# A graph network layer with a software pipeline over five stages: the order of each engine's work inside a period is changed

### Which function is being tuned?

```python
def _mlp(emb, w1, w2):
    h = jax.nn.relu(emb @ w1 / jnp.sqrt(jnp.float32(w1.shape[0])))
    return h @ w2 / jnp.sqrt(jnp.float32(w2.shape[0]))
r = edge_vec / jnp.linalg.norm(edge_vec, axis=1, keepdims=True)
sh1 = SQRT3 * r
xs, xd = (x[edge_src], x[edge_dst])
s1 = jnp.concatenate([xs[:, :8], xd[:, :8]], axis=1)
v1 = jnp.concatenate([xs[:, 8:].reshape(E, 8, 3), xd[:, 8:].reshape(E, 8, 3)], axis=1)
w = _mlp(emb, fc1_w1, fc1_w2)          # split into Wss, Wvv, Wsv, Wvs, each [E, 16, 8]
vdot1 = jnp.einsum('euk,ek->eu', v1, sh1) / SQRT3
s_t = a1 * (jnp.einsum('eu,euw->ew', s1, Wss) + jnp.einsum('eu,euw->ew', vdot1, Wvv))
v_t = a1 * (jnp.einsum('eu,euw->ew', s1, Wsv)[:, :, None] * sh1[:, None, :] + jnp.einsum('euk,euw->ewk', v1, Wvs))
w2 = _mlp(emb, fc2_w1, fc2_w2)         # split into Ass, Avv, Bss, Bvv, Csv, Cvs, each [E, 8, 8]
vdot2 = jnp.einsum('euk,ek->eu', v_t, sh1) / SQRT3
scal = a2 * (jnp.einsum('eu,euw->ew', s_t, Ass) + jnp.einsum('eu,euw->ew', vdot2, Avv))
gates = a2 * (jnp.einsum('eu,euw->ew', s_t, Bss) + jnp.einsum('eu,euw->ew', vdot2, Bvv))
vecs = a2 * (jnp.einsum('eu,euw->ew', s_t, Csv)[:, :, None] * sh1[:, None, :] + jnp.einsum('euk,euw->ewk', v_t, Cvs))
edge_out = jnp.concatenate([jnp.tanh(scal), (vecs * jnp.tanh(gates)[:, :, None]).reshape(E, 24)], axis=1)
edge_out = edge_out * norm[:, None]
out = _layernorm(x + jax.ops.segment_sum(edge_out, edge_dst, num_segments=num_nodes))
```

### Which lines change?

The tiles and the arithmetic stay. In PSUM the vector sums turned back (`vs`) move from bank `p1` to bank `p3`, beside `r_near` and `q_near`, and the scalar sums turned back (`st_ps`) move to the end of `p1`. TensorE: the weights of kind 1 are filled and the scalar sums turned back one iteration later, behind the out sums; the vector sums are turned back behind the scalar sums and the scatter. VectorE: the dots of VT with the directions come an iteration later, between the products of block `two`; the first step of VT waits for the vector sums too. ScalarE: the scalar sums are brought back early in the next iteration; `hot_rows` moves behind `vector_sums_out`. GpSimd: the last addition of the dots moves up to behind the second gather, the directions down; the wait for VectorE's vector products ahead of the third gather is replaced by one for its dot products ahead of the sixth.

```diff
--- before.py
+++ after.py
@@ -201,11 +201,11 @@
         p3 = ctx.enter_context(nc.psum_tensor("p3", [P, 512], F32))
         hid_ps = ph[:, 0:G * 2 * H].rearrange("p (t h) -> p t h", h=2 * H)
         xd_ps = ph[:, G * 2 * H:G * 2 * H + G * F].rearrange("p (t f) -> p t f", f=F)
-        vs_ps = p1[:, 0:3 * G * C]
+        vs_ps = p3[:, 0:3 * G * C]
         vs = vs_ps.rearrange("p (k t w) -> p k t w", k=3, t=G)
-        r_near = p3[:, 0:2 * 3 * G].rearrange("p (a t k) -> p a t k", a=2, k=3)
-        q_near = p3[:, 2 * 3 * G:2 * 3 * G + 3 * G * C].rearrange("p (k t w) -> p k t w", k=3, t=G)
-        st_ps = p1[:, 3 * G * C:4 * G * C]
+        q_near = p3[:, 3 * G * C:6 * G * C].rearrange("p (k t w) -> p k t w", k=3, t=G)
+        r_near = p3[:, 6 * G * C:6 * G * C + 6 * G].rearrange("p (a t k) -> p a t k", a=2, k=3)
+        st_ps = p1[:, 7 * G * C:8 * G * C]
         osum_ps = p1[:, 0:4 * G * C]
         th_ps = p1[:, 4 * G * C:6 * G * C]
         scat_ps = p1[0:F, 6 * G * C:6 * G * C + WINDOW]
@@ -675,29 +675,29 @@
                         along_rest(two)
                     if zero is not None:
                         gathers(zero, 0, (1,))
-                    if one is not None and i != -1:
-                        directions(one)
-                    if two is not None:
-                        pool.wait_ge(pv_done, two.n(2, 1))
-                        pool.sem_inc(gathers_begun, 1)
+                    if two is not None:
+                        along_last(two)
                     if zero is not None:
                         gathers(zero, 0, (2,))
                     if three_on is not None:
                         emb_less_first(three_on)
+                    if one is not None and i != -1:
+                        directions(one)
                     if zero is not None:
                         gathers(zero, 0, (3,))
-                    if two is not None:
-                        along_last(two)
                     if four is not None:
                         messages_scalar(four, windows, more)
                     if zero is not None:
                         gathers(zero, 0, (4,))
                         hid_less_first(zero)
-                        gathers(zero, 0, (5,))
+                    if two is not None:
+                        pool.wait_ge(psv_done, two.n(1, 1))
+                        pool.sem_inc(gathers_begun, 1)
+                    if zero is not None:
+                        gathers(zero, 0, (5, 6))
                     if three_on is not None:
                         emb_less_second(three_on)
                     if zero is not None:
-                        gathers(zero, 0, (6,))
                         hid_less_second(zero)
                         gathers(zero, 0, (7,))
                         if is_general:
@@ -897,13 +897,13 @@
                         turning = None
                     if three_on is not None:
                         emb_first(three_on)
+                    if four is not None:
+                        out_sums_out(four)
+                    if three is not None:
+                        scalar_sums_back(three)
                     if turning is not None:
                         row_shifts(turning)
                         off_rows(turning)
-                    if four is not None:
-                        out_sums_out(four)
-                    if turning is not None:
-                        hot_rows(turning)
                     if four is not None:
                         four_sums_back(four)
                     if zero is not None:
@@ -911,12 +911,14 @@
                         hidden_first(zero)
                     if one is not None:
                         rows_laid_out(one, is_general, (1, 0))
+                    if three_on is not None:
+                        emb_second(three_on)
                     if zero is not None:
                         hidden_second(zero)
                     if two is not None:
                         vector_sums_out(two)
-                    if three_on is not None:
-                        emb_second(three_on)
+                    if turning is not None:
+                        hot_rows(turning)
                     if two is not None:
                         scalar_sums_out(two)
                     if three is not None:
@@ -925,8 +927,6 @@
                             if not three.is_last():
                                 one_hot(three)
                         gate_sums_out(three)
-                    if two is not None:
-                        scalar_sums_back(two)
 
                     if i in (0, 1):
                         act.wait_ge(s_norm2, 1)
@@ -1013,9 +1013,9 @@
             def vector_sums_turned(a):
 
                 pe.wait_ge(vs_t_out, a.n(1, 1))
-                wait(pe, th_out, a.n(1, -1))
-                wait(pe, osum_out, a.n(1, -1))
-                wait(pe, vt_done, a.n())
+                pe.wait_ge(r_moved, a.n(1, 1))
+                wait(pe, msg_done, a.n(2, -2))
+                wait(pe, vtr_done, a.n())
                 nc.tensor.transpose(vs_ps[:, 0:P], vs_t[:, 0, :], identity[:, :])
                 nc.tensor.matmul(vs_ps[:, P:P + P // 2], vs_t[:, 1, :], halves[:, :], start=True, stop=True
                                  ).then_inc(vs_back, 1)
@@ -1031,7 +1031,6 @@
 
             def scalar_sums_turned(a, before):
                 pe.wait_ge(st_t_out, a.n(1, 1))
-                pe.wait_ge(vt_done, a.n(1, 1))
                 if before is not None:
                     pe.wait_ge(acc_done, before)
                 nc.tensor.matmul(st_ps, st_t[:, :], halves[:, :], start=True, stop=True).then_inc(st_back, 1)
@@ -1062,7 +1061,6 @@
                 pe.wait_ge(gates_t_out, a.n(1, 1))
                 pe.wait_ge(osum_t_out, a.n(1, 1))
                 pe.wait_ge(st_out, a.upto(1, 2))
-                pe.wait_ge(vt_done, a.upto(1, 2))
                 wait(pe, acc_done, a.n(windows, more))
                 wait(pe, th_out, a.n())
                 wait(pe, osum_out, a.n())
@@ -1076,12 +1074,10 @@
                     mm = nc.tensor.matmul(scat_ps, msg[:, t, 0:F], hot[:, par, t, :], start=(t == 0), stop=(t == G - 1))
                 mm.then_inc(scat_mm, 1)
 
-            def scatter(a, beside, is_general):
+            def scatter(a, is_general):
                 pe.wait_ge(msg_done, a.n(2, 2))
                 pe.wait_ge(th_out, a.n(1, 1))
                 pe.wait_ge(osum_out, a.n(1, 1))
-                if beside is not None:
-                    pe.wait_ge(vt_done, beside.n(1, 1))
                 if not is_general:
                     pe.wait_ge(hot_done, a.n(1, 1))
                     wait(pe, acc_done, a.n())
@@ -1097,9 +1093,17 @@
                 windows, more = (NW, 1) if is_general else (1, 0)
 
                 def body(at, i):
-                    zero, one, two, three, four = (stage(at, by, i) for by in (2, 1, 0, -1, -2))
+                    zero, one, two, three, four, five = (stage(at, by, i) for by in (2, 1, 0, -1, -2, -3))
                     if four is not None:
                         out_sums(four)
+                    if two is not None:
+                        if four is not None:
+                            pe.wait_ge(po_done, four.n(2, 2))
+                        elif three is not None:
+                            pe.wait_ge(pc_done, three.n(1, 1))
+                        fill(two, 1, at.par)
+                    if three is not None:
+                        scalar_sums_turned(three, None if five is None else five.n(windows, windows + more))
                     if zero is not None:
                         hidden(zero, is_general)
                     if one is not None and not is_general:
@@ -1127,8 +1131,11 @@
                             pe.wait_ge(po_done, three.n(2))
                         fill(three, 5, at.par)
                     if two is not None:
+                        scalar_sums(two)
+                    if four is not None:
+                        scatter(four, is_general)
+                    if two is not None:
                         vector_sums_turned(two)
-                        scalar_sums(two)
                     if three is not None:
                         pe.wait_ge(pge_done, three.n(1, 1))
                         fill(three, 6, at.par)
@@ -1138,18 +1145,9 @@
                         elif two is not None:
                             pe.wait_ge(psv_done, two.n(1, 1))
                         fill(one, 0, 1 - at.par)
-                    if four is not None:
-                        scatter(four, two, is_general)
                     if three is not None:
                         gate_sums(three, two)
-                    if one is not None:
-                        if three is not None:
-                            pe.wait_ge(po_done, three.n(2, 2))
-                        elif two is not None:
-                            pe.wait_ge(pc_done, two.n(1, 1))
-                        fill(one, 1, 1 - at.par)
```

(38 more changed lines are left out.)

### What did one profiled run look like?

How to read it: one execution, slowest core, us unless ns; L and a number is a source line. 1 busy time by engine, 2 the same in 40 slices (tenths; PEclk the granted TensorE clock), 3 DMA queues, 4 the chain that set the end, 5 groups by cost and what they waited for, 6 DMA issues and landing times.

```text
span 6483.9 us, 218586 instructions
## 1 busy us (share of the span) xinstructions
PE 5771.6 (89%) x67802; PEld 5497.6 (85%) x67802; DVE 5997.8 (93%) x7727; ACT 4046.7 (62%) x12100; POOL 5025.8 (78%) x6871
## 2 busy tenths in 40 slices
PE   2999999999999999999999999999999999999997
PEld 2888888888888888888888888888888888888886
DVE  5999999999999999999999999999999999999998
ACT  3666666666666666666666666666666666666663
POOL 4877777877777778777777787777777777787773
PEclk9999999999999999999999999999999999999998
DMA  4444344444444444444444444444434444444442
GB/s 128 86 89 88 86 87 90 86 91 86 87 90 86 87 90 86 89 88 86 88 89 86 89 88 87 90 85 87 90 86 87 90 86 88 89 86 90 86 87 53
DMA packets 1671528, 569.93 MB, mean 88 GB/s; under 512 B 1535556, under 2 KB 1619493, under 8 KB 1670946
## 3 DMA queue, kind: packets, MB, share of 16 engines
q1 hardware_dynamic: 1568321, 516.43, 36.6%
q0 software_dynamic: 103168, 53.03, 4.8%
HBM read 302.19 MB, written 7.26 MB: 48 GB/s over the span
## 4 chain that ended last, share of the span: by engine, by line
PE 85%; issue 10%; POOL 2%; DVE 2%; ACT 1%; DMA 0%; DVEq 0%; ACTq 0%; another core or an unknown queue 0%; POOLq 0%; SPq 0%
PE p L990 48%; PE pw L985 20%; PE p L1076 5%; PE ph L973 3%; PE ph L962 3%; PE p L1019 2%; PE p L1037 1%; PE p L1071 1%; PE p L1069 1%; PE p L1020 1%; POOL nodes L650 1%; POOL hid_rest L639 0%; DVE inv L1416 0%; POOL S L619 0%; ACT vs_t L800 0%
## 5 line engine op out<-in xcount | busy, mean ns | idle before, releaser
L650 POOL DMA_INDIRECT nodes<-x_rows,idx x3224 | 3124.0, 969 | 1135.1 <-DVE prods L1241 417.1
L990 PE MATMUL p<-identity,prods 128*128 128x128 f32 x29016 | 3534.1, 274 | 4.5 <-ACT gates_t L817 0.7
L990 PEld LDWEIGHTS p<-identity,prods 128*128 128x128 f32 x29016 | 3199.4, 143 | 30.4 <-issue 8.4
L985 PE MATMUL pw<-w_stack,hid_t 128*128 128x128 bf16 x22568 | 1688.0, 220 | 165.6 <-issue 134.0
L985 PEld LDWEIGHTS pw<-w_stack,hid_t 128*128 128x128 bf16 x22568 | 1399.0, 98 | 278.6 <-issue 229.7
L1283 DVE TENSOR_TENSOR prods<-pw,M 128x1024 f32<-128x1024 f32 x806 | 976.4, 1211 | 0.0
L1241 DVE TENSOR_TENSOR prods<-pw,V 128x2048 f32<-128x2048 f32 x403 | 914.3, 2269 | 9.4 <-ACT acc L934 6.2
L846 ACT ACTIVATE off_hot<-node_iota,off_base 128x42 f32<-128x42 f32 x3216 | 752.4, 317 | 13.0
L1260 DVE TENSOR_TENSOR prods<-pw,S 128x1024 f32<-128x1024 f32 x403 | 493.3, 1224 | 271.6 <-remote 247.9
L1293 DVE TENSOR_TENSOR prods<-pw,VT 128x1536 f32<-128x1536 f32 x403 | 705.6, 1751 | 3.1 <-PE pw L985 0.7
L805 ACT ACTIVATE st_t<-p 128x128 f32<-128x128 f32 x403 | 111.8, 278 | 869.0 <-PE p L990 869.0
(11 more groups left out here) (130 smaller groups left out, 7892.7 us busy)
## 6 DMA issues: line engine op xcount, KB each, us to landing
dstb<-in_dst SPq DMA_DIRECT2D x403, 504.0 KB
nodes<-x_rows,idx POOLq DMA_INDIRECT x3224
emb_stack<-emb_parts SPq DMA_DIRECT2D x2418, 20.0 KB
emb<-in_emb_t SPq DMA_DIRECT2D x403, 40.0 KB
hid_t<-hid_parts SPq DMA_TRANSPOSE x806
idx<-in_src SPq DMA_DIRECT2D x403, 4.0 KB
xw<-x SPq DMA_DIRECT2D x403, 7.9 KB
vecs<-in_vec SPq DMA_DIRECT2D x403, 12.0 KB
```

The lines of the kernel that those rows point to most:

```text
L650: nc.gpsimd.indirect_dma_start(nodes[:, p, t, side, :], None, x_rows, bass.IndirectOffsetOnAxis(ap=idx[:, p, side, t:t + 1], axis=0)).then ...
L985: mm = nc.tensor.matmul(pw[:, slot, t, :], hid_t[:, layer, a.par, t, :], w2_stack[:, lo:lo + W], start=True, stop=True)
L990: return nc.tensor.matmul(out, column, identity[:, :], start=first, stop=last, is_transpose=True)
```

### How long did it take before?

| | |
|---|---|
| measured, median of 3 | 6456.14 us |
| the profiled execution | 6485.79 us, its span 6483.9 us |
| mean granted TensorE clock | 0.995 |
| busy: TensorE, weight loads | 5771.6 us (89%), 5497.6 us (85%) |
| busy: VectorE | 5997.8 us (93%) |
| busy: ScalarE | 4046.7 us (62%) |
| busy: GpSimd | 5025.8 us (78%) |
| chain of waits that ended last | TensorE 85%, issue 10%, GpSimd 2%, VectorE 2% |
| VectorE, cross products L1260 | 403 times, 1224 ns; 271.6 us idle ahead |
| VectorE, dot products L1268 | 403 times, 1220 ns; 122.0 us idle ahead |
| TensorE, vector sums turned back L1019 | 403 times; 367.9 us idle ahead |

### What was predicted before the run?

The prediction took VectorE to set the pace, with 0.86 us a period of waits ahead of its cross and dot products. Removing about 0.5 us, 403 times, takes 200 us from 6456, giving 6256 us, range 6110 to 6420.

### Faster or slower?

Change in run time: +0.84%.

The changed kernel takes 6512.38 us, the median of 9 runs (6496.27 to 6518.45), against 6455.52 us, the median of 10 runs of the kernel before (6444.17 to 6466.92). The ratio is 1.0084 (95%: 1.0074 to 1.0094): it is slower by 0.84%, or 57 us. The forecast was 6256 us with a range up to 6420 us, and slower had a chance of 0.15.

What follows compares the result with a forecast made beforehand.

Steps and rivals of the forecast that it cites:

- VectorE sets the pace: Steady stretch: VectorE busy 1874.17 of 2000 us, period about 15.64 us; TensorE not far behind at 1822.54 us.
- the front waits shrink: Waits ahead of cross products (L1260) and dot products (L1268), together 0.86 us a period: about 0.5 us goes.
- The sum: Whole kernel: about 0.5 of 0.86 us a period removed, 403 times, 200 us: 6456 - 200 = 6256 us.
- the rival: At VT: late vector sums make a new 1.3 us wait against 0.86 removed, giving 6633 us; slower had chance 0.15.
- the likeliest case: Whole kernel: 6256 us, with about 0.5 us a period saved; faster had chance 0.80.
- no work is added: Whole kernel: the change neither adds nor removes work, so only waits enter the forecast.
- The lag ahead of the cross products: At L1260: unexplained late start after 1.62 us idle; 0.3 to 0.7 us hidden in each such period, rest kept.
- only changes its order: TensorE ahead of the cross products' fill (L1260): its work there is reordered only; no size given.

### Why was the prediction wrong?

**The main cause.** The change takes 0.52 us a period out of VectorE's waits ahead of its products, and the same time comes back at the end of the period: the time is 0.84% longer, and 1.42% in a second comparison. Two things together cause it. TensorE turns the vector sums back only behind the scalar sums and the scatter, and GpSimd's new order goes with late signals from TensorE early in the period. With both put right the kernel took 6379.06 us, 100 us less than the changed one beside it and as much as the kernel before; with either alone it gained nothing.

**What was forecast.** VectorE sets the pace; it stood still 0.86 us a period ahead of the cross and dot products; 0.5 us of that was to go, 200 us in 403 periods. The alternative, put at 0.15: the vector sums, turned back behind the scalar sums and the scatter, reach VectorE late and make a new wait ahead of VT. VT holds the first layer's vectors, which VectorE makes in two steps (L1313, L1319) ahead of the out products.

**VectorE sets the pace, and the front waits shrink: right.** VectorE is busy 93% in both profiles, and what it loses ahead of the scalar, cross and dot products, against instructions that nothing holds, went from 1.06 to 0.54 us a period, 0.52 us. The wait of the dot products for GpSimd's last addition is gone, as forecast.

**The sum: wrong, it had no term for the tail.** That is the step that failed. The new order moves the waits of VectorE from the front of the period to its tail. It stands 0.15 us ahead of the window add, 0.33 ahead of VT and 0.19 between VT's two steps, 0.66 us together, where it had stood 0.02. The forecast named this wait as the rival, with 1.3 us, but gave it a low chance and left it out of the likeliest case; half of that size is enough. 0.52 us at the front and 0.12 between the two steps of the messages' vectors (L1336, L1341) are gained, 0.64 more is lost at the tail, and the loss of VectorE is 1.20 us a period before and after. A third of the tail was never in any sum: "no work is added" held for the instructions but not for their spacing. A gate product had stood between VT's two steps, where one needs the other's result; side by side the second starts 0.46 us after the first, which itself takes 0.35, and 0.19 us are lost in each of 403 periods, 77 us. The steps of the messages' vectors, which stood side by side before and no longer do, give 0.12 us of it back.

**The tail is real, but it isn't a price that can be taken off by itself.** With the vector sums turned back ahead of the scatter, and the window added behind VT, the tail fell to 0.19 us, and the time stayed (6482.61 against 6478.94 us on one chip). With ScalarE's copy of the vector sums moved forward the tail fell to 0.25, the ratio to before stayed too (1.0128 against 1.0142). In both most of the time came back ahead of the scalar and cross products, where VectorE stands for TensorE's fills (0.94 and 0.84 us where it was 0.54).

With GpSimd's order and wait of before put back alone, the waits ahead of the products are gone altogether, but the tail grew to 1.42 us and the kernel took 1.0277 of the time before. The traces show why the first gain is worth nothing there. Counted from the start of the vector products, VT starts at 12.71 us in the changed kernel and at 12.73 us with GpSimd's order put back: it follows ScalarE's copy of the vector sums, the scalar sums, the scatter and the sums turned back, and the copy begins at 8.96 and at 8.87 us. ScalarE comes to it late in both, but what it waits for last is different. In the changed kernel it is the out sums, whose signal comes late; from there on it works with hardly a pause up to the copy. With GpSimd's order put back it stands again just ahead of the copy, for GpSimd's subtraction in the hidden layer, a wait that the changed kernel doesn't have (ScalarE's waits, 1000 to 6000 us, in the one and in the other):

```profile
ACT osum_t L822 <- PE p L990: 977.5, 305, 3.6
```

```profile
ACT hid_parts L794 <- POOL hid_rest L639: 300.8, 315, 1.1
```

This is read from the traces; no run takes one of these waits of ScalarE away by itself. With both edits, GpSimd's old order and the vector sums ahead of the scatter, VT started at 12.29 us. The kernel took 6379.06 us, 100 us (1.5%) less than the changed kernel on the same chip; VectorE lost 0.65 us ahead of the products and 0.27 at the tail, and the period was 15.39 us. So the main cause of the outcome is a pair: TensorE hands VT's input over late, and with GpSimd's new order TensorE's early sums and fills reach the others late. Each hides behind the other: with the first removed alone the kernel kept its time, with the second alone it became slower, and only without both was it faster than the changed one. Even then it is only equal to the kernel before (0.9992): the rest of the change, the scalar sums turned back an iteration later, the dots of VT between other products, the move in PSUM, is worth nothing that the measurement shows.

**The lag ahead of the cross products.** The prediction left it unexplained: in the kernel before a fill was issued at 3254.81, and VectorE started at 3257.50 after 1.62 us idle. The trace's records of semaphores show what it is. The signals of VectorE, ScalarE and GpSimd's additions and products come within 13 ns of the ends that the trace gives. TensorE's come up to 2 us and more behind them, several close together. The means of this lag, us from the end in the trace to the signal ("GpSimd's old order" is the changed kernel with GpSimd's order and wait of before; "both edits" has the vector sums turned ahead of the scatter as well):

| signal | before | changed | GpSimd's old order | both edits |
|---|---|---|---|---|
| out sums (early in the period) | 0.01 | 1.14 | 0.01 | 0.01 |
| fill for the scalar products (behind the out sums; before, behind the gate sums) | 0.29 | 0.95 | 0.01 | 0.01 |
| hidden layer | 0.01 | 1.69 | 0.01 | 0.65 |
| fill for the cross products | 1.08 | 1.28 | 0.28 | 0.78 |
| scalar sums (late in the period) | 0.01 | 0.45 | 0.03 | 0.07 |

A signal was over 0.15 us late in 0.157 of the time before and in 0.268 of it in the changed kernel. In the timeline of before, ScalarE's copy of the out sums starts with no idle time shown:

```profile
3255.16 0.36 ACT L822 ACTIVATE osum_t<-p 128x256 f32<-128x256 f32 x1
```

In that of after it waits 3.36 us for sums whose last matmul ends at 3259.61 by the trace (start, us, instruction [idle before it]):

```profile
3257.65 1.96 PE L990 MATMUL p<-identity,prods 128*128 128x128 f32 x16 [0.70 <-issue]
...
3259.45 0.96 POOL L650 DMA_INDIRECT nodes<-x_rows,idx  x1 [0.16 <-issue]
3259.45 0.61 PE L985 MATMUL pw<-w_stack,hid_t 128*128 128x128 bf16 x8
...
3261.06 0.38 ACT L822 ACTIVATE osum_t<-p 128x256 f32<-128x256 f32 x1 [3.36 <-PE p L990]
...
3261.08 1.23 DVE L1250 TENSOR_TENSOR prods<-pw,S 128x1024 f32<-128x1024 f32 x1
```

The copy waits for the out sums alone, VectorE's scalar products for the fill behind them, and both start at 3261.06 and 3261.08. Their signals came at 3260.96 and 3261.06, 1.35 us after the end that the sums have in the trace, and 0.09 us apart, for work whose ends the trace has 0.45 us apart. The Trainium skill, Perfetto Trace Analysis, section "Tensor Engine Instruction (MATMUL, LD_WEIGHTS)", says that the profiler works TensorE's end times out from the instruction's size and doesn't observe when the array is done. The traces here agree: only TensorE's signals stray from the ends, here by 1.35 us. The forecast took the ends at their word and judged by them that TensorE "only changes its order" ahead of the fill.

**What holds TensorE's signals back: open.** In the kernel before GpSimd waited for VectorE's vector products before its third gather (329.3 us in 204 waits between 1000 and 6000 us) and so mostly stood still while the out sums ran:

```profile
POOL nodes L650 <- DVE prods L1241: 329.3, 204, 1.8
```

In the changed kernel its gathers run through there: a gather is under way for 0.58 of the out sums' time, before for 0.25. With its old order put back the lags of the early signals (out sums, hidden layer) went from 1.14 and 1.69 us to 0.01. That shows that GpSimd's order in the period sets them. It doesn't show by which part of the chip, nor whether TensorE's work itself ends later than the trace has it or only its signals come late. Nor do the lags go away for good. In the kernel before, with the attributes' parts brought forward on ScalarE and GpSimd, that of the cross products' fill fell from 1.08 to 0.22 us, and that of the scalar products' fill rose from 0.29 to 0.96. The first guess, that the loads of the attributes are what TensorE stands for, fell with the same edit: it made the kernel before 2% slower. In the changed kernel, where one subtraction of GpSimd was moved for it, the time rose to 7488 to 7733 us, 17 to 21% over that of the kernel before. There the lags moved to the end of the period: 0.04 us for the out sums, but 1.90 for the scalar sums, 1.88 for the scatter and 2.02 for the gate sums. That is what ScalarE, and then TensorE itself, stood for. The trace, of the execution of 7488.29 us, has TensorE at 1.2 GHz for 761 us; at 2.4 GHz that work takes half, so at most 380 us of some 1000 us lost are the clock, and the rest is waits.

**What stays open of the size.** The two traces differ by 15 us and the medians by 57, so the equal losses of 1.20 us a period explain why nothing was gained, and not the 57 us. 12 of 342 periods in the changed kernel are longer than 16.5 us, 19 us together above the median one, and none before; its few stretches at the lower clock are among them. The kernel before has two kinds of periods, about 15.2 and 16.25 us, and its profiled execution, 30 us above its median, may have had more of the long kind. That is not shown, since there is no second trace of it. It bears on the forecast: 30 us are 0.07 us a period, so the median execution may have had less than 0.86 us to give away. On the chip where the kernel with both edits ran, the kernel before took 6379.87 us, 106 us less than its profiled execution; that is 0.26 us a period, which puts its period there at 15.39 us by estimate, the same as with both edits.

### What carries over to other kernels?

A wait taken away from the engine that sets the pace is worth its time only if the next thing that the engine needs is ready earlier too: put the arrival time of every later input in the same period into the sum, and a rival that the rows allow belongs into the likeliest case at its smallest size, not at zero. Two dependent instructions side by side on VectorE cost more than their durations here (0.46 us from start to start for 0.35); keep independent work between them. Compare an engine's signals, and not only its ends, before a wait for it is called unexplained. Where two waits hold a pipeline in turns, undo them together as well as one by one before judging either: here, against the changed kernel, each alone was worth nothing or less, and both 1.5%.

### What did the runs show of the hardware?

- TensorE's signals came up to 2 us and more after the ends in the trace, some within 0.1 us of each other, and the lag depended on GpSimd's order in the period (0.01 or 1.14 us mean for the same sums). Signals of VectorE, ScalarE and GpSimd's additions and products came within 13 ns.
- A GpSimd subtraction of 0.44 us moved ahead of two gathers and a wait made the kernel 17 to 21% slower than the kernel before: TensorE stood idle, in one instance for 2.96 us, and 0.6 us after it went on its granted clock fell to 1.2 GHz, where it was for some 500 of 5000 us in all; the 16 transposes during which it fell took 3.12 us, and 1.94 at 2.4 GHz.
- Two dependent VectorE instructions of 0.35 us started 0.46 us apart (VT's steps), another such pair 0.39 us apart (the steps of the messages' vectors, before); independent ones started 0.07 to 0.13 us ahead of their forerunner's end.
- The same change cost 0.84% in one comparison and 1.42% in another (1.0084, 1.0074 to 1.0094, and 1.0142, 1.0123 to 1.0161). The kernel before took 6394.96 us on one chip and 6379.87 on another.
